# ScalarE's partial products over 1024 columns: summed by accumulating DMA transfers instead of POOL adds

**Trace summary.** The page is one execution under the profiler, slowest core; times in us unless marked ns, Lnnn a source line. Parts: engine busy times, 40 slices in busy tenths (PEclk is TensorE's granted clock), DMA queues, the critical chain, the costliest instruction groups (busy, mean ns, idle before and its releaser), DMA issues.

```text
span 1337.9 us, 19711 instructions
## 1 busy us (share of the span) xinstructions
PE 1286.0 (96%) x5616; PEld 977.9 (73%) x5616; DVE 1034.7 (77%) x3246; ACT 755.5 (56%) x2572; POOL 989.7 (74%) x708
## 2 busy tenths in 40 slices
PE   3699999999999999999999999999999999999997
PEld 2466777877777777777778777787777777777786
DVE  3599888678886888768886788867888588876781
ACT  1355666456654666556665566655665556654672
POOL 6689888768886788858886688876888668753561
PEclk9899999999999999999999999999999999999998
DMA  6732222122222232222222222212222122221000
GB/s 179 209 81 55 62 69 62 53 47 64 67 55 57 50 65 66 55 49 62 65 63 51 51 62 63 67 45 55 62 62 62 55 52 62 61 60 42 1 1 1
DMA packets 179312, 81.90 MB, mean 61 GB/s; under 512 B 138498, under 2 KB 148106, under 8 KB 179076
## 3 DMA queue, kind: packets, MB, share of 16 engines
q1 hardware_dynamic: 102132, 71.52, 20.1%
q10 hardware_dynamic: 66832, 6.57, 3.7%
q0 software_dynamic: 10240, 2.58, 2.0%
HBM read 74.12 MB, written 6.49 MB: 60 GB/s over the span
## 4 chain that ended last, share of the span: by engine, by line
PE 84%; DVE 10%; issue 2%; POOL 2%; DMA 1%; ACT 0%; ACTq 0%; SPq 0%; POOLq 0%; DVEq 0%
PE ps_ring L392 57%; PE ps_l L368 13%; DVE acc L654 7%; PE ps_mlp L412 5%; PE ps_ring L401 4%; PE ps_mlp L428 3%; POOL emb L312 2%; PE ps_mlp L437 1%; DVE pairs L620 1%; DVE x1l L626 1%; DVE sum_next L631 1%; DMA x_dram<-emb 1%; ACTq L483 0%; DMA emb<-in_table,rows_of 0%; PE ps_mlp L444 0%
## 5 line engine op out<-in xcount | busy, mean ns | idle before, releaser
L654 DVE SCALAR_TENSOR_TENSOR acc<-ps_ring,x0t,acc 128x128 f32<-128x128 f32 x2816 | 770.4, 341 | 196.1 <-PE ps_ring L392 195.0
L518 ACT ACTIVATE prod<-ps_ring,x0t 128x128 f32<-128x128 f32 x2048 | 558.1, 384 | 488.0 <-PE ps_ring L392 487.2
L333 POOL TENSOR_TENSOR prod<-prod 128x1024 f32<-128x1024 f32 x192 | 460.0, 2396 | 241.8 <-ACT prod L518 240.1
L392 PE MATMUL ps_ring<-wh,x1h 128*128 128x512 f32 (+1 forms) x1280 | 599.7, 469 | 21.1 <-DVE acc L654 12.1
L392 PE MATMUL ps_ring<-wl,x1h 128*128 128x512 f32 (+1 forms) x1280 | 500.7, 391 | 0.0
L392 PE MATMUL ps_ring<-wh,x1l 128*128 128x512 f32 (+1 forms) x1280 | 498.4, 389 | 0.0
L312 POOL DMA_INDIRECT emb<-in_table,rows_of x320 | 329.2, 1029 | 66.8 <-issue 38.7
L392 PEld LDWEIGHTS ps_ring<-wh,x1h 128*128 128x128 f32 x1280 | 241.8, 189 | 116.9 <-issue 34.7
L392 PEld LDWEIGHTS ps_ring<-wl,x1h 128*128 128x128 f32 x1280 | 242.4, 189 | 77.0 <-issue 34.4
L392 PEld LDWEIGHTS ps_ring<-wh,x1l 128*128 128x128 f32 x1280 | 241.4, 189 | 52.1
L368 PE MATMUL ps_l<-pairs,ws 117*128 117x512 f32 x448 | 229.1, 593 | 0.6 <-DVE pairs L620 0.6
(11 more groups left out here) (31 smaller groups left out, 296.2 us busy)
## 6 DMA issues: line engine op xcount, KB each, us to landing
pairs<-x_dram SPq DMA_DIRECT2D x224, 234.0 KB
same<-x_dram SPq DMA_DIRECT2D x32, 234.0 KB
emb<-in_table,rows_of POOLq DMA_INDIRECT x320, 2.6
xt_dram<-spread ACTq DMA_DIRECT2D x32, 80.0 KB
x0t<-xt_dram SPq DMA_DIRECT2D x32, 80.0 KB, 3.1
gram<-in_w SPq DMA_DIRECT2D x3, 832.0 KB, 7.9
w<-in_w SPq DMA_DIRECT2D x1, 2496.0 KB, 12.9
x_dram<-emb ACTq DMA_DIRECT2D x32, 72.0 KB, 2.8
```

Of the source, the lines that this page charges most:

```text
L333: nc.gpsimd.tensor_tensor(part[:, :, 0:wide], part[:, :, 0:wide], part[:, :, a * wide:(a + 1) * wide], ALU.add).then_inc(s_fold, 1)
L392: mm = nc.tensor.matmul(out, x[:, g % 2, P * s:P * s + P], w[:, cols], start=(m == 0), stop=(m == 2))
L518: ins = nc.scalar.mul(prod[:, q % 2, i, P * at:P * at + P], ring("y", j, i)[:, P * n:P * n + P], x0t[:, g % 3, f % 4, 2 * h + i, f // 4:f ...
L654: nc.vector.scalar_tensor_tensor(to, src, x0, to, ALU.mult, ALU.add).then_inc(s_acc, 1)
```

**Timings so far.**

| | before |
|---|---|
| median of 3 runs | 1341.41 us (1340.89 to 1343.24) |
| the profiled execution, its own time | 1340.54 us, span 1337.9 us |
| TensorE busy | 1286.0 us (96%) |
| VectorE busy | 1034.7 us (77%) |
| POOL busy | 989.7 us (74%) |
| ScalarE busy | 755.5 us (56%) |
| granted clock of TensorE | 0.992 |
| DMA moved | 81.90 MB, mean 61 GB/s |
| share of the chain that ended last | TensorE 84%, VectorE 10%, POOL 2%, DMA 1% |

**Computes.**

```python
for W in filters:                       # f0, f1, f2
    b, f, d = x0.shape                  # 1024, 39, 16
    g = xk.shape[1]                     # 39, then 128, 128
    z = jnp.einsum('bfd,bgd->bfgd', x0, xk).reshape(b, f * g, d)
    cur = jnp.einsum('bpd,pm->bmd', z, W)
    outs.append(cur)
    xk = cur
result = jnp.concatenate(outs, axis=1)  # summed over d
...
h = jnp.maximum(h @ W_top1 + b_top1, 0.0)
h = jnp.maximum(h @ W_top2 + b_top2, 0.0)
y = h @ W_top3
```

**Modification.** The three adds of 128 x 1024 elements per half (two banks of 512) on POOL become DMA transfers from `prod` to `prod` with an adding write, issued from POOL's queue. Each waits until the one before it has landed. The folds of 512 and 256 columns stay on POOL; they come at group 9 of the half rather than at group 7, behind a wait for the third transfer.

```diff
+FOLD_AT = GROUPS - 1
...
+        s_added = sem("s_added")
...
                 wide = GF * P
-                at = (NA + 1) * q
                 for a in range(1, NA):
                     if k == ON_ACT[a]:
                         pool.wait_ge(s_prod, act_banks(q, k))
-                        if a > 1:
-                            pool.wait_ge(s_fold, at + a - 1)
-                        nc.gpsimd.tensor_tensor(part[:, :, 0:wide], part[:, :, 0:wide],
-                                                part[:, :, a * wide:(a + 1) * wide], ALU.add
-                                                ).then_inc(s_fold, 1)
-                if k == ON_ACT[-1]:
-                    pool.wait_ge(s_fold, at + NA - 1)
+                        wait(pool, s_added, LAND * ((NA - 1) * q + a - 1))
+                        pool.dma_start(part[:, :, 0:wide], part[:, :, a * wide:(a + 1) * wide],
+                                       accum_op=ALU.add).then_inc(s_added, LAND)
+                if k == FOLD_AT:
+                    pool.wait_ge(s_added, LAND * (NA - 1) * (q + 1))
                     nc.gpsimd.tensor_tensor(part[:, :, 0:2 * P], part[:, :, 0:2 * P],
                                             part[:, :, 2 * P:4 * P], ALU.add
                                             ).then_inc(s_fold, 1)
-                    pool.wait_ge(s_fold, at + NA)
+                    pool.wait_ge(s_fold, 2 * q + 1)
...
                 if k == GROUPS - 1:
-                    pool.wait_ge(s_fold, at + NA + 1)
+                    pool.wait_ge(s_fold, 2 * q + 2)
                     pool.wait_ge(s_acc, dve_ops(q, k))
```

**Estimate beforehand.** The prediction took TensorE to set the time, with POOL off the path. From 1341.4 us it took 4 for TensorE's shorter waits for VectorE and added 5 for the end, near 1343 us, range 1333 to 1364.

**After the run.** Change in run time: +17.8%.

The changed kernel takes 1582.52 us (median of 4 runs, 1573.28 to 1584.26) against 1341.97 us: 1.178 times the time before, 95% interval 1.173 to 1.183. It is some 240 us slower.

A forecast was written before the change was run, and what follows sets the result against it.

The forecast's parts named there:

- the steady part: Layer 2's successive halves: three transfers fit and two buffers serve, so a later x2t should hold nobody up; no time added.
- Three fit into one half of 21 us: POOL's three adding transfers per half of layer 2, estimated at 5 to 8 us each, fit into a 21 us half.
- The duration: Each 512 KB adding transfer was estimated at 5 to 8 us, from plain loads plus reading the destination.
- Products and sums have two buffers.: In the steady part, two buffers of products and sums mean a later x2t should hold nobody up.
- Without POOL's adds VectorE gets faster, and TensorE gets some 4 us of it.: VectorE's 929 ns pair products may fall; of TensorE's 12.1 us of waits for VectorE, some 4 us come back.
- At the end, 3 to 6 us more.: At the kernel's end, a 5 to 8 us transfer replaces POOL's last 2.38 us add: 3 to 6 us more.
- The other tail: Adding halves the DMA rate, transfers crowd pair loads, VectorE is late every chunk: 1380 us or more; any slowdown, chance 0.44.

**Why the prediction was wrong.**

The prediction was 1343 us, range 1333 to 1364; measured were 1582.52 us. (Its own sum, 1341.4 - 4 + 5, gives 1342.4.) It forecast next to no change, because it put the steady part, the 64 halves one after the other, at nothing; that is where the 240 us are.

**The main cause.** POOL works its queue in order. In each of the 64 halves of layer 2 it issued a transfer, waited for its landing before the next issue, and did so three times; then came the folds, x2t (the half's sum, which frees the buffers of products and sums and which TensorE's gram matmuls need) and two gathers before it could issue the next half's first transfer. This took 23.4 us in the mean, while the kernel before had a half every 19.6 us: over 63 steps 238.5 us, of the 244.3 us by which the profiled spans differ. POOL never caught up: in none of the halves 1 to 63 did it wait for products ahead of the first transfer. Two changes of POOL's order alone show it: with two gathers moved behind the first issue, where POOL waits anyway, the kernel took 1452.61 us; with the third landing's wait, the folds and x2t moved behind the next half's first issue, it took 1350.08 us, with the same transfers, bytes and buffers. The Trainium skill, "PSUM — Partial Sum Buffer", section "Engine vs sequencer instructions", calls GpSimd's queue strictly FIFO; by that rule a wait for a landing holds up all that stands behind it, and the traces agree: POOL stood idle for 580 us, waiting for landings, ahead of its issues and folds.

**The step that failed: "Three fit into one half of 21 us", from which it followed that a later x2t holds nobody up.** The duration was right: forecast were 5 to 8 us, measured 5.0 / 5.7 / 8.2 us (least, median, most). Three are 17.1 us. But they were set against the half as if POOL had nothing else in its order. From the first issue to the first fold it took 18.4 us in the mean, and folds, x2t and two gathers come behind in series, the other 5.0 us of 23.4. Also, the half was not 21 us: the 64 writes of x2t in the kernel before lie 19.6 us apart in the mean. The times of the kernel before (folds 1.57 and 0.77 us, x2t 0.75, two gathers of 1.03) add up to 5.1 us, so that even at the forecast's own lower bound, three transfers of 5 us, POOL's order would have come to an estimate of 20.1 us, already more than 19.6; with the measured 5.7 us it is 22.2 us.

**"Products and sums have two buffers."** Buffers cover a delay, not an engine that is slower in every half. With a third buffer of both the time stayed at 1584.24 us, and the wait for x2t moved from ScalarE and VectorE to TensorE's gram matmuls, 79.4 to 188.5 us.

**Without POOL's adds VectorE gets faster, and TensorE gets some 4 us of it.** The first half of this step holds: pair products went from 929 to 714 ns in the mean, 48 us of VectorE's time in all. The median barely moved (692 to 682 ns); what went are the longest, 2.9 us before and 1.7 us after. The Trainium skill, "SBUF — State Buffer", section "Who interferes with whom", says that a VectorE instruction with two inputs in SBUF contends with a GpSimd instruction that reads SBUF; the fall agrees with it. The second half does not: with POOL's chain out of the way (1350.08 us) TensorE still waited 13.6 us for VectorE ahead of its first matmuls of a bank, against 12.1 us before. The 4 us did not come back.

**At the end, 3 to 6 us more.** In the changed kernel this cannot be seen by itself, as POOL lags there: TensorE starts its last gram matmuls 24.8 us behind the end of ScalarE's last products, against 5.4 us before. In the kernel of 1350.08 us, where POOL does not lag, it is 11.4 us, 6.0 us more than before, at the upper bound of the forecast. The reason given, one transfer in place of one add, was too simple: the three transfers of the last half stand in a row from the moment when the first had its products, and the last one lands 8.4 us behind the last products. The remaining 4.5 us of that kernel were lost in its first few chunks and stayed the same up to the end; no run shows the cause.

**The other tail: the transfers crowd the pair loads, and 1380 us or more follow.** Its number was on the right side, its mechanism was not. VectorE's waits for pair loads grew from 9.7 to 15.2 us only. The kernel before with 1.5 MB of adding transfers per half beside it, on which no sum waited, took 1381.18 us; and the kernel with the folds moved carried the same bytes at 1350.08 us, with 16.1 us of waits for pair loads. The bytes are not the cause of the 240 us.

**The clock.** TensorE's granted clock was 0.932 after against 0.992 before, its busy time 1355.9 against 1286.0 us. With the folds moved and the transfers kept it was 0.986, busy 1289.7 us. The drop goes with the stalls: after 9 us in which TensorE was busy for 0.9 us only, waiting for x2t, its granted clock was 0.50 (1.2 GHz) over the next 2.8 us and 1.00 (2.4 GHz) after that. It is not a cause by itself, as the halves go at POOL's pace.

What stays open: why adding transfers beside the kernel before cost 40 us (TensorE was busy 15.5 us more and waited 26.0 us more ahead of its first matmuls of layer 2, for VectorE and for ScalarE's copies; POOL was busy 1118.0 us and pair products took 1060 ns); where the 4.5 us at the start come from; and how long the adding itself is in a transfer, since no plain copy of the same shape was run.

**What to carry to other kernels.**

Work handed from an in-order engine to DMA leaves the engine's busy time but not its order: write down one period of that engine with each wait for a landing in it, and compare that sum, not the busy share, with the period of the engine that sets the pace. If it is longer, change the order before the amount: put the wait for a landing behind the next issue, and other work where the engine waits anyway. A further buffer cannot help an engine that is late in every period.

**What the runs showed of the hardware.**

- An adding transfer of 512 KB (128 x 2 rows of 2 KB, SBUF to SBUF) took 5.0 us at best and 5.7 us in the median to its landing, and its issue occupied POOL for 1.25 us; that of a gather took 1.06 us in the mean. A transfer of 768 KB took 6.6 us in the median. The Trainium skill, "DMA: Bandwidth & Descriptors", section "Anatomy of one DMA — SWDGE (gpsimd) path", gives 2.0 us and bytes at 436 GB/s for a DMA issued from GpSimd, by which 512 KB would be an estimate of 3.2 us; the measurement is 5.0 us, and decides.
- TensorE did not feel the traffic of the run of 1350.08 us: at 182.6 MB in all instead of 81.9 MB, and the DMA engines 75% busy rather than 26% in the middle of the kernel, it was busy 298.9 of 300 us, as before.
